# Two decoder layers with routed experts on one core: another call order in the front, and two quads of the shared expert cut into single calls

**Profiler page.** One profiled execution on the slowest core, in us unless ns is written; L12 is line 12 of the kernel. 1 busy time (PEld: TensorE's weight loads), 2 busy tenths in 40 slices (PEclk: granted clock), 3 DMA queues, 4 the chain that ended last, 5 costly groups with the idle time before them and its releaser, 6 DMA issues. The chain is left out here.

```text
span 524.6 us, 9866 instructions
## 1 busy us (share of the span) xinstructions
PE 390.9 (75%) x2616; PEld 274.3 (52%) x2616; DVE 365.5 (70%) x1289; ACT 243.6 (46%) x527; POOL 270.1 (51%) x307
## 2 busy tenths in 40 slices
PE   1488599886978366998999999959234585758985
PEld 1164387654656222344888788733123464547763
DVE  1878849798398867474777767666577766888731
ACT  1678534333044342342677767624222446547541
POOL 3145200577772777750344444447777777774021
PEclk9877869895895558799999999979655577577697
DMA  7790000011110114412777988722121332332241
GB/s 209 214 292 2 6 6 5 32 59 54 55 51 16 51 51 131 121 35 50 145 179 164 166 174 174 155 62 53 50 55 53 91 94 53 90 95 77 72 134 48
DMA packets 68189, 47.53 MB, mean 91 GB/s; under 512 B 40188, under 2 KB 61772, under 8 KB 68140
## 3 DMA queue, kind: packets, MB, share of 16 engines
q1 hardware_dynamic: 55755, 22.93, 18.1%
q0 software_dynamic: 9952, 22.96, 16.0%
q10 hardware_dynamic: 2432, 1.05, 0.7%
HBM read 15.93 MB, written 18.62 MB: 66 GB/s over the span
## 5 line engine op out<-in xcount | busy, mean ns | idle before, releaser
L601 POOL DMA_INDIRECT sorted_rows<-hc,pos x96 | 98.0, 1020 | 70.2 <-DVEq L1073 41.8
L1915 POOL DMA_INDIRECT AT<-expert_rows,places x96 | 92.3, 962 | 32.2 <-issue 27.4
L1722 POOL DMA_DIRECT2D expert_rows<-AT x62 | 44.4, 716 | 71.6 <-ACT AT L1806 70.6
L1799 ACT ACTIVATE AT<-bank,WE 128x256 f32<-128x256 f32 x124 | 52.1, 471 | 30.4 <-PE bank L1743 30.2
L1756 PE MATMUL bank<-WE,hcT 128*128 x248 | 50.6, 222 | 0.6 <-DVE hcT L1777 0.6
L1757 PE MATMUL bank<-WE,hcT 128*128 x248 | 48.9, 223 | 0.0
L1758 PE MATMUL bank<-WE,hcT 128*128 x248 | 47.9, 220 | 0.0
L1776 DVE TENSOR_SCALAR hcT<-AT 128x512 f16<-128x512 f32 x62 | 26.6, 429 | 26.1 <-ACT AT L1799 26.0
L1777 DVE SCALAR_TENSOR_TENSOR hcT<-AT,hcT 128x512 f16<-128x512 f32 x62 | 42.9, 692 | 2.1
L2252 DVE SCALAR_TENSOR_TENSOR X<-AT,gk,X 128x128 f32<-128x128 f32 x96 | 27.6, 348 | 8.9 <-DMA AT<-expert_rows,places 8.3
L1923 POOL DMA_DIRECT2D out<-X x16 | 11.5, 741 | 36.6 <-DVE X L2318 32.0
(11 more groups left out here) (297 smaller groups left out, 1083.1 us busy)
## 6 DMA issues: line engine op xcount, KB each, us to landing
expert_rows<-AT POOLq DMA_DIRECT2D x62, 128.0 KB, 2.8
hcT<-ME SPq DMA_DIRECT2D x32, 129.0 KB, 2.1
out<-X POOLq DMA_DIRECT2D x16, 128.0 KB, 2.4
sorted_rows<-zeros SPq DMA_DIRECT2D x15, 128.0 KB
sorted_rows<-hc,pos POOLq DMA_INDIRECT x96
AT<-expert_rows,places POOLq DMA_INDIRECT x96, 2.5
WE<-in_L_ffn_rW SPq DMA_DIRECT2D x1, 1024.0 KB, 9.9
WE<-in_L_ffn_rW SPq DMA_DIRECT2D x2, 512.0 KB, 8.4
```

The lines of the kernel that those rows point to most:

```text
L601: nc.gpsimd.indirect_dma_start(out=sorted_rows, out_offset=bass.IndirectOffsetOnAxis(ap=pos[:, n * NK + c:n * NK + c + 1], axis=0), in_=u1 ...
L1722: pool.dma_start(expert_rows[bass.ds(b * BLK, BLK), :].rearrange("(t q) d -> q t d", q=P), ys[k]).then_inc(x_st[k], 16)
L1799: ins = nc.scalar.activation(hf[par][:, s], HB[par][:, s], ACT.Gelu, bias=bias[c], scale=UN1)
L1915: nc.gpsimd.indirect_dma_start(out=y[:, c, :], out_offset=None, in_=expert_rows, in_offset=bass.IndirectOffsetOnAxis(ap=places[:, at:at + ...
```

**Old kernel.**

| what | value |
|---|---|
| median of 3 runs | 524.79 us |
| the profiled execution's own time | 526.41 us |
| its span | 524.6 us |
| PE busy | 390.9 us (75%) |
| DVE busy | 365.5 us (70%) |
| POOL busy | 270.1 us (51%) |
| ACT busy | 243.6 us (46%) |
| mean granted clock of TensorE | 0.798 |

**Reference program.**

```python
x = x + tanh(g_xattn[0]) * L0_xattn(layernorm(x), ctx)   # softmax over 64 context rows, pooled context, W_qv
x = x + tanh(g_ffn[0])   * L0_ffn(layernorm(x))          # below
x = x + tanh(g_xattn[1]) * L1_xattn(layernorm(x), ctx)   # 8 heads, each sees every 8th context row
x = x + tanh(g_ffn[1])   * L1_ffn(layernorm(x))          # the first token of a batch picks 2 of 8 experts

def L0_ffn(x):
    shared = gelu(x @ sW1 + sb1) @ sW2 + sb2             # 128 -> 512 -> 128, every token
    weights = softmax(x @ gW + gb)                       # 15 experts, the best 3 of each token
    routed  = sum of the 3 chosen experts' outputs, weighted
    return shared + routed + x
```

**Change tried.** In the front the lists of ScalarE, VectorE and TensorE keep their calls and get another order; a piece of it on VectorE (before on the left as `-`):

```diff
                 add_attention(4)
+                place(3)
                 second_scales(4)
                 product(6)
                 hat_weights(6)
-                gate(3)
+                count(3)
                 split_low(4)
                 add_attention(5)
                 second_scales(5)
+                gate(2)
+                choose(4)
+                split_low(5)
+                place(4)
                 add_normalised(4)
+                hat_weights(7)
+                gate(3)
                 product(7)
-                hat_weights(7)
-                add_normalised(5)
-                split_low(5)
+                count(4)
                 add_attention(6)
+                choose(5)
                 second_scales(6)
-                choose(4)
-                count(4)
+                place(5)
+                add_attention(7)
                 split_low(6)
                 gate(4)
-                place(4)
-                add_attention(7)
...
```

`moved`, a scratch of the table of places, lies in `hc` in place of `uT`. In the last stage the shared expert's quads 6 and 7, which ran through the helpers of the second stage ahead of everything else, become calls of their own with their own semaphores and buffers:

```diff
+            late_hf = [spare[:, 3072 + 512 * k:3584 + 512 * k] for k in range(2)]
+            late_yT = [spare[:, 4096 + QTOK * k:4096 + QTOK * (k + 1)] for k in range(2)]
+            late_hid = hcf.bitcast(F16).rearrange("p (g h c t) -> p g h c t", g=2, h=2, c=4)
...
+                def late_hidden(g, c):
+                    q, cs, o = late_chunk(g, c), slice(c * P, (c + 1) * P), HB[c % 2][:]
+                    ug, ul = (uT[:, h, g * QTOK:(g + 1) * QTOK] for h in range(2))
+                    after(pe, l_hf, q - 2)
+                    mm(o, S1[:, 0, cs], ug, start=True, stop=False)
+                    mm(o, S1[:, 1, cs], ug, start=False, stop=False)
+                    mm(o, S1[:, 0, cs], ul, start=False, stop=True).then_inc(l_h, 1)
...
+                    after(pe, l_lo, late_chunk(g, c))
+                    mm(YB[:], S2[:, 0, cs], late_hid[:, k, 0, c, :], start=False, stop=False)
+                    mm(YB[:], S2[:, 1, cs], late_hid[:, k, 0, c, :], start=False, stop=False)
+                    ins = mm(YB[:], S2[:, 0, cs], late_hid[:, k, 1, c, :], start=False, stop=(c == 3))
...
+                late_gelu(7, 2)
                 normalise(0)
+                late_gelu(7, 3)
                 stage_tokens(0)
...
+                late_split(6, 0)
+                late_split(6, 1)
+                late_split(6, 2)
+                late_split(6, 3)
+                late_split(7, 0)
+                late_split(7, 1)
                 combine(0)
                 first_norm(0)
                 scales(0)
+                late_split(7, 2)
+                late_split(7, 3)
                 less_maximum(0)
                 combine(1)
                 probabilities(0)
                 first_norm(1)
                 scales(1)
+                late_add(6)
                 add_attention(0)
                 second_norm(0)
                 second_scales(0)
+                late_add(7)
```

The last stage's lists of layer 1's own calls are reordered too, on TensorE for instance:

```diff
                 scores(2)
+                hidden(0)
                 transpose_rows(1)
-                hidden(0)
+                transpose_probabilities(2)
+                router_scores(1)
+                attention_output(2)
+                outputs(0)
                 hidden(1)
-                transpose_probabilities(2)
-                attention_output(2)
-                router_scores(1)
-                outputs(0)
+                hidden(2)
+                outputs(1)
+                transpose_rows(2)
                 transpose_tokens(3)
-                outputs(1)
-                scores(3)
-                hidden(2)
                 hidden(3)
```

More of the change, by code:

```diff
@@ L750, in _ @@
+                normalise_first(4)
+                similarity_exp(2)
+                normalise_first(5)
                 high_half(12)
[L751 to L760, removed]
+                save_tokens(4)
@@ L761, in _ @@
+                normalise_first(6)
                 normalise_second(0)
                 split_high(0)
+                save_tokens(5)
                 save_probabilities(2)
+                high_half(13)
+                similarity_exp(3)
                 pooled_exp(1)
-                save_tokens(4)
-                similarity_exp(3)
-                normalise_first(6)
+                save_tokens(6)
+                save_rows(0)
                 normalise_first(7)
-                save_rows(0)
+                high_half(14)
@@ L791, in _ @@
+                save_rows(3)
+                save_probabilities(6)
+                normalise_second(4)
+                split_high(4)
+                save_rows(4)
                 save_probabilities(7)
                 gate_exp(2)
-                save_rows(3)
-                pooled_exp(2)
                 gate_exp(3)
                 save_gates(0)
[L797 to L801, removed]
@@ L804, in _ @@
                 save_rows(5)
+                gate_exp(4)
+                save_gates(1)
                 normalise_second(6)
                 split_high(6)
-                gate_exp(4)
+                gate_exp(5)
+                save_gates(2)
+                save_rows(6)
+                gate_exp(6)
                 save_gates(3)
-                save_rows(6)
-                save_gates(4)
                 normalise_second(7)
                 split_high(7)
-                gate_exp(5)
+                save_gates(4)
+                save_gates(5)
                 save_rows(7)
-                save_gates(5)
-                gate_exp(6)
+                gate_exp(7)
                 save_gates(6)
-                gate_exp(7)
                 save_gates(7)
@@ L1105, in _ @@
                 pooled_maximum(0)
-                first_statistics(3)
+                first_statistics(2)
+                pooled_batch_maximum(0)
+                first_scales(2)
+                pooled_less_maximum(0)
+                probabilities(0)
                 late_hat_weights(3)
+                less_maximum(1)
                 late_keys(0)
-                pooled_batch_maximum(0)
                 late_keys(1)
-                probabilities(0)
-                pooled_less_maximum(0)
+                pooled_weights(0)
@@ L1124, in _ @@
                 product(0)
+                hat_weights(0)
                 late_query_bias(1)
-                pooled_columns(0)
-                hat_weights(0)
+                late_out_weights(0)
+                probabilities(2)
                 less_maximum(3)
-                probabilities(2)
                 add_attention(0)
+                second_scales(0)
                 pooled_maximum(1)
-                second_scales(0)
+                product(1)
+                late_out_weights(1)
@@ L1133, in _ @@
+                late_out_weights(2)
                 pooled_batch_maximum(1)
-                late_out_weights(0)
-                late_out_weights(1)
-                product(1)
+                less_maximum(4)
                 pooled_less_maximum(1)
-                late_out_weights(2)
+                split_low(0)
                 late_out_weights(3)
-                split_low(0)
                 late_columns()
                 pooled_weights(1)
+                add_normalised(0)
+                probabilities(3)
@@ L1143, in _ @@
+                choose(0)
+                pooled_rows(1)
                 product(2)
[L1144 to L1149, removed]
                 pooled_columns(1)
                 hat_weights(1)
+                probabilities(4)
+                less_maximum(5)
+                count(0)
                 hat_weights(2)
-                count(0)
@@ L1154, in _ @@
-                less_maximum(5)
-                gate(0)
-                probabilities(5)
[L1157 to L1161, removed]
+                place(0)
+                add_attention(1)
+                second_scales(1)
+                less_maximum(6)
+                hat_weights(3)
+                product(3)
+                probabilities(5)
                 split_low(1)
@@ L1164, in _ @@
                 second_scales(2)
-                less_maximum(6)
                 choose(1)
+                add_normalised(1)
+                place(1)
                 split_low(2)
-                product(3)
+                product(4)
                 less_maximum(7)
-                place(1)
+                gate(0)
+                probabilities(6)
                 count(1)
+                pooled_maximum(2)
+                add_attention(3)
+                pooled_batch_maximum(2)
+                second_scales(3)
+                pooled_less_maximum(2)
+                choose(2)
+                split_low(3)
+                pooled_weights(2)
+                place(2)
+                product(5)
                 gate(1)
-                add_normalised(2)
-                probabilities(6)
                 probabilities(7)
[L1176 to L1191, removed]
                 pooled_rows(2)
@@ L1194, in _ @@
                 hat_weights(4)
+                choose(3)
+                add_normalised(2)
+                add_normalised(3)
```

(218 more changed lines are left out.)

217 lines of the change are left out of this document (112 added, 105 removed).

**Effect.** Change in run time: -0.7%.

The changed kernel takes 521.74 us (median of 20 runs) against 525.23 us for the kernel before (20 runs, same sitting): ratio 0.993, 95% interval 0.9904 to 0.9956. That is 3.5 us faster, clear of noise and under 1%. Single executions of either kernel spread over 8 us, so parts of one or two microseconds need many runs. All medians here are of all runs, while the ratios and their intervals leave out executions that lie over 1.5% above the fastest of the same kernel, so that a ratio can differ from the quotient of the two medians.

The account below looks back on a forecast made before the run. The prediction took the front to be bound by TensorE and the last stage by GpSimd's gathers. It summed 524.8 - 4 (front) - 2 (behind the last gather) = 518.8, forecasting 519 us, range 511 to 526.

Parts of the forecast that it names:

- the likeliest class named: Whole kernel: faster by over 1%, chance 0.52, against 0.37 for within 1% and 0.11 for slower by over 1%.
- TensorE's chain, not the scatters, sets the start of the routed blocks: Front: TensorE ends at 189.19 us, then needs 58 us of shared expert until the first routed block at 247.41.
- The lead that the prediction read as 4 us: Before the first routed block: sorted rows load from 237.74 to 243.34, leaving that path about 4 us of slack.
- the new order closes the gaps between the scatters: Front: choose and place move up in VectorE's list, closing most of the scatters' 9.8 us of waits in two gaps.
- the front ends 4 us earlier on TensorE and hands on all of it: Front: its end on TensorE comes some 4 us earlier, and all of that reaches the kernel's end.
- taking the late quads apart gains next to nothing: Last stage: the shared expert's two quads were already nearly free before the first combine, so separating them gains next to nothing there.
- the last stage gives 2 us behind the last gather: The 55 us behind the last gather: earlier expert batches leave TensorE less arrears, worth 2 us.
- The way to a slower kernel: Front: VectorE's new order holds back a product or scale; the front ends 6 us later, time 531 us.

Follow-up runs that it names:

- the delayed kernel: The kernel before with 20 idle GpSimd memsets put ahead of the last quad's scatters: 535.79 us against 524.57, ratio 1.0249.

**Why the prediction was nearly right, and which of its steps weren't.**

The main cause of the measured outcome is the front's new order. With the front changed alone the kernel took 521.8 us against 525.1 in one sitting (ratio 0.9942, interval 0.9907 to 0.9977) and 523.5 against 524.9 in another; with the last stage changed alone it took 524.3 against 525.1 in each of two measurements of 12 runs, and 524.8 against 524.9 in another sitting. In the traces the first routed block goes from 247.41 to 244.00 us, and all behind it moves along: the first gather from 350.99 to 347.78. The time measured was 521.74 us, 3.5 under the kernel before, where 519 was forecast, 5.8 under; it is faster by less than 1%, so the likeliest class named was the wrong one of two near ones.

**That TensorE's chain, not the scatters, sets the start of the routed blocks: right, and shown.** Some 12 us of idle work ahead of the last scatters left the changed kernel's first routed block at 242.49 us. The lead that the prediction read as 4 us was 2.7 in the kernel before: it took the row's end (237.74 + 5.60) for the time at which TensorE could start, and the delayed kernel shows 6.98 us from load to block. The same delay in the kernel before cost 10.3 us there and 11 us of the whole by the medians (13 by the ratio of 1.0249).

**That the new order closes the gaps between the scatters, and that these then hold nothing up: right, and little of it was needed.** The two gaps of 9.8 us became two of 1.7 (0.83 and 0.89), and the last scatter comes 19 us earlier, which bought 16 us of lead in place of 2.7. This was the most striking change in the profile, and hardly any of it is in the time. A little of it was needed: with the load where it was, the rows would have let the first block start at 237.74 + 6.98 = 244.72 us, an estimate from the delayed kernel, and TensorE came to it at 244.00 (241.26 with the front alone). So the first 0.7 us (3.5) let TensorE's gain through, and the rest bought nothing.

**That the front ends 4 us earlier on TensorE and hands on all of it: right in kind, too large in the changed kernel's trace.** There the end moved by 2.0 us (189.19 to 187.18), and the stretch behind it, which the prediction held fixed at 58 us, became 56.8; in the other traces with the new front it was 56.5 to 57.3, so the routed blocks got 3.4 us all the same. With the front changed alone the end moved by 3.8 and 5.1 us in two traces, near the forecast, and the time by 2.6 us. Whether the new front shortens that stretch stays open: with the old front it was 58.1 to 58.3 us in three traces and 56.7 in a fourth, and two of these three and the fourth are of one kernel. Where the rest went can be read from VectorE's last instruction of `choose`, the call that picks a quad's experts (start, us):

| quad | 0 | 1 | 2 | 3 | 4 | 5 | 6 | 7 |
|---|---|---|---|---|---|---|---|---|
| before | 87.64 | 108.24 | 122.16 | 129.82 | 163.49 | 174.00 | 180.55 | 186.51 |
| after | 78.46 | 99.89 | 115.39 | 126.38 | 144.88 | 157.66 | 170.90 | 183.30 |
| earlier by | 9.2 | 8.4 | 6.8 | 3.4 | 18.6 | 16.3 | 9.7 | 3.2 |

The new order is 16 to 19 us ahead at quads 4 and 5 and keeps 3.2 of it at quad 7. VectorE's additions of the attention to the tokens show where: for quads 4 to 7 they start 13.8, 13.0, 2.9 and 3.7 us earlier than before. So the lead goes between quads 5 and 6. TensorE ends quad 5's attention outputs at 134.19 and starts quad 6's at 146.74, 12.6 us later (before 147.87 and 150.98, 3.1 us later), since its new list has among others `ranks(4)` in between, which waits for `choose(4)`:

```profile
145.32 0.24 PE L1423 MATMUL bank<-M,tri 128*128 128x60 f16 x1 [2.10 <-DVE M L1053]
...
146.74 0.74 PE L1387 MATMUL bank<-Wp,hcT 128*128 128x128 f32 x2
```

The granted clock adds to it, as the changed kernel's windows (start:end, length, busy us of PE, PEld, DVE, ACT and POOL with instructions, granted clock, DMA share, GB/s) show:

```profile
60.00:80.00 20.00, 19.28 (x151) 14.86 (x152) 17.33 (x66) 14.69 (x33) 3.64 (x4) 1.00 0.03 7
140.00:160.00 20.00, 16.98 (x75) 12.49 (x74) 14.02 (x72) 4.00 (x9) 15.20 (x16) 0.50 0.15 50
```

From 60 to 80 us the clock is 1.00 (2.4 GHz) where before it was 0.66, and VectorE is busy for 17.3 us, not 12.0. From 140 to 160 it is 0.50 (1.2 GHz) where before it was 0.90: quad 6's attention outputs take 7.5 us at the lower level, where before they took 4.3 at the upper. All six traces with the new front have 0.50 to 0.68 there, and the five with the old one 0.90 to 1.00. VectorE waits 3.9 us for quad 6's outputs, and ScalarE 17.6 us for VectorE's scales, as the waits of the changed kernel from 137 to 187 us show (total us, times, longest us):

```profile
ACT ln_out L298 <- DVE rs L281: 17.6, 3, 12.8
...
DVE X L1017 <- PE bank L1389: 3.9, 1, 3.9
```

Behind that, quad 7's second scales start at 171.20 us, 7.2 after its attention was added (164.01), since VectorE's list has a split, a gate, two additions, a count and `choose(6)` in between; before, they followed after 1.0 us. That these two places in the lists and the lower clock ate the lead was read from the traces; none of them was undone by itself.

**That taking the late quads apart gains next to nothing: borne out as far as it was measured, and not isolated.** No run had it alone. Together with layer 1's new order it took 524.7 us against 525.0 (36 runs and 64), so the two give at most 1.5 us. The reason given holds: the first combine starts 16.8 us after the first gather in the kernel before and 16.9 in the changed one. Even where it started 19.4 us after it, with the quads' calls put ahead of layer 1's, the gathers kept their pace (120.6 us).

**That the last stage gives 2 us behind the last gather: not borne out.** This term was mis-sized. In the changed kernel's trace the stretch behind the last gather is 0.9 us shorter (53.3 to 52.4), and alone the changed last stage gave 0.3 us in 36 runs, with 2 us outside what they allow. It isn't settled why some traces look kinder: the last stage lasted 170.7 to 173.5 us in six traces with layer 1's new order, 172.9 to 175.7 in four of kernels with the old last stage, and 170.3 in one with the quads apart and layer 1's old order. What it does go with is TensorE's granted clock in the 12 us that begin 12 us after the last gather:

| granted clock there | last stage, us |
|---|---|
| 0.86 to 0.90 | 170.3, 170.7 |
| 0.72 | 171.4, 171.9, 173.5 |
| 0.61 | 172.0, 172.6 |
| 0.50 to 0.57 | 172.9, 173.6, 175.5, 175.7 |

The last stage changed alone, one and the same kernel, had 0.86, 0.72 and 0.72 there. A trace for each kernel can't tell an order's effect from that, and whether the clock sets the length isn't shown. The prediction also put the last gather's end at 469.76; the last gather starts at 471.32, so the tail it spoke of was 53, not 55 us.

**The way to a slower kernel**, that a held-back product makes the front end 6 us later, did not come in the time. In one trace of eleven the front did end 4.6 us later than before (193.76), at the lower clock that is told of below.

**What to carry to other kernels.**

When two paths meet at a stage's start, find the one that comes last before crediting a change to the other: here the scatters came 19 us earlier, and all but some 1 to 4 us of that was for nothing. A delay put on the suspected path, in both kernels, settles it: some 12 us moved the next stage's start by nothing in one and by 10 in the other. For a gain under 1% in a kernel whose executions spread over 8 us, no single trace and no 12 runs are enough: the front alone read as 1.4 us in one sitting and 3.3 in the next. And one kernel measured twice in one sitting, the last stage changed alone, had the ratios 0.9966 and 0.9992: a difference of that size between two kernels says nothing.

**What the runs showed of the hardware.**

The same front code ran at different granted clocks. With the new order, in five traces the stretch from 60 to 80 us had 1.00 and the front ended at 184.1 to 188.6 us; in a sixth, a single one, it had 0.61 and the front ended at 193.8, later than with the old order (188.9 to 190.7 us, at 0.66 to 0.74, in five traces). In the sixth TensorE had been busy for 3.31 of the 5 us from 55 to 60, in the changed kernel for 4.83, and the clock from 60 to 65 us was 0.50 and 1.00. The rows, the changed kernel first:

```profile
55.00:60.00 5.00, 4.83 (x29) 2.99 (x28) 4.80 (x13) 3.19 (x9) 0.00 (x0) 0.91 0.01 2
60.00:65.00 5.00, 4.79 (x30) 3.48 (x30) 4.76 (x9) 1.92 (x5) 1.16 (x1) 1.00 0.00 0
```

and the changed kernel with layer 1's order back:

```profile
55.00:60.00 5.00, 3.31 (x22) 2.73 (x21) 4.79 (x13) 3.82 (x10) 0.00 (x0) 0.86 0.00 2
60.00:65.00 5.00, 5.00 (x19) 4.10 (x18) 3.54 (x9) 1.40 (x3) 1.16 (x1) 0.50 0.00 0
```

So part of what the new order gives in the front hangs, as far as these traces tell, on the clock that it is granted, and that isn't the order's alone. The Trainium skill's page "TensorE: Matmul & The Clock Gate", in its Part 1, says that the point at which the clock changes varies from run to run of one kernel. These traces agree that it varies, with 0.61 and 1.00 at the same place of the same code, in two kernels that differ only behind the front.

GpSimd's indirect DMAs paced themselves alike everywhere: 120.2 to 120.6 us from the first of the 96 gathers to the last in all eleven traces, whatever the other engines did.
